# A transformer block with a top-k similarity matrix: parts of its front stage on TensorE, GpSimd and ScalarE

### Which function is being tuned?

```python
sim = einsum("bhnd,bhmd->bnm", Q, K) / (sqrt(d) * H)      # from ctx, (4, 256, 256)
threshold = top_k(sim, 76)[0][:, :, -1:]                  # k = int(256 * 0.3)
A = sigmoid(sim) * (sim >= threshold)
A = (A + swapaxes(A, -1, -2)) * 0.5
x = x + (1 - gamma) * layernorm(x) + gamma * A            # gamma = sigmoid(gamma_raw)
x = x + experts(layernorm(x))                             # router: sigmoid(ln @ router_w), best of 8
```

### What does the change do?

- The sum of adj and its transpose is accumulated in PSUM by TensorE: for each half one matmul of the identity with adj, and two with adj as the stationary operand in place of transposes. VectorE reads the sum from PSUM.
- For batches 0 to 2 GpSimd selects the values (`selected`) and normalises the updated x; batch 3 stays on VectorE.
- The first statistics of tiles 2 to 7 come from ScalarE: a copy with an accumulated sum, then a square about the mean with an accumulated sum. GpSimd scales both. Tiles 0 and 1 stay on VectorE.
- m8 is doubled, so that VectorE can go on while GpSimd reads the threshold; the buffer asum goes.

```diff
@@ -111,9 +110,12 @@
         ones = sb("ones", [P, P])
         onesb = sb("onesb", [P, P], BF16)
         zero = sb("zero", [P, D])
-        m8 = sb("m8", [P, 2, 8])
+        m8 = sb("m8", [P, 2, 2, 8])
         spare = sb("spare", [P, 1])
         stats = sb("stats", [P, T, 6])
+        sums = sb("sums", [P, T])
+        sqs = sb("sqs", [P, T])
+        nmean = sb("nmean", [P, T])
         mv = sb("mv", [P, T, 2])
         rstd = sb("rstd", [P, T])
         veps = sb("veps", [P, T])
@@ -190,7 +192,7 @@
         names = """x_in0 x_in1 ctx_in w0_in gam_in router_in rope_k_in wkr_in w1q_in kcq_in wo_in kckv_in
             gate_in up_in down_in zero_out ident_ok masks_ok kvr_ok ctxT_ps ctxT_ok g_ps g_ok uT_ps uT_ok
             sim_ps sim_ok sig_ok kvrT_ps kvrT_ok a_ps a_ok wkr_zero wrT_ps wrT_ok fold_ps fold_ok woT_ps woT_ok m_ps m_ok
-            gam_ok adj_ok adjT_ps stat_ok base_ok x1_ok stat1_ok rstd_ok ln_ok
+            gam_ok kth_ok adj_ok asum_ps stat_ok xsum_ok xmean_ok xsq_ok base_ok x1_ok stat1_ok rstd_ok ln_ok
             lnT_ps lnT_ok logit_ps route_ok onehot_ok rank_ps pos_ok slot_ok scat_out
             xs_in0 xs_in1 xs_in2 xsT_ps xsT_ok gate_ps up_ps silu_ok hid_ok hidT_ps hidT_ok y_ps ys_ok wst_ok ys_out0 ys_out1
             yg_in0 yg_in1 yg_in2 yg_in3 yg_in4 yg_in5 yg_in6 yg_in7 rope_q_in stat2_ok rstd2_ok ln2_ok ln2T_ps ln2T_ok
@@ -360,7 +362,8 @@
 
             def base(b):
                 for t in (2 * b, 2 * b + 1):
-                    pool.wait_ge(S["stat_ok"], t + 1)
+                    if b == 0:
+                        pool.wait_ge(S["stat_ok"], t + 1)
                     link(pool, "pool_step", n, inv_std(t))
                     link(pool, "pool_step", n, pool.tensor_scalar(ln_sb[:, t, :], x_sb[:, t, :], mv[:, t, 0:1],
                                                                   rstd[:, t:t + 1], ALU.subtract, ALU.mult))
@@ -368,11 +371,33 @@
                     pool.tensor_tensor(x_sb[:, t, :], x_sb[:, t, :], ln_sb[:, t, :], ALU.add).then_inc(S["base_ok"], 1)
 
             base(0)
+            pool.wait_ge(S["xsum_ok"], T - 2)
+            pool.tensor_scalar(nmean[:, 2:T], sums[:, 2:T], -1.0 / D, None, ALU.mult).then_inc(S["xmean_ok"], 1)
+            pool.tensor_scalar(mv[:, 2:T, 0], sums[:, 2:T], 1.0 / D, None, ALU.mult)
+            pool.wait_ge(S["xsq_ok"], T - 2)
+            link(pool, "pool_step", n, pool.tensor_scalar(mv[:, 2:T, 1], sqs[:, 2:T], 1.0 / D, None, ALU.mult))
+
+            def selected(b):
+                pool.wait_ge(S["kth_ok"], 2 * b + 2)
+                pool.wait_ge(S["sig_ok"], b + 1)
+                for t in (2 * b, 2 * b + 1):
+                    kth = (TOPK - 1) % 8
+                    link(pool, "pool_step", n, pool.tensor_scalar(adj[:, t, :], sim[:, t, :], m8[:, b % 2, t % 2, kth:kth + 1], None, ALU.is_ge))
+                    pool.tensor_tensor(adj[:, t, :], adj[:, t, :], sig[:, t, :], ALU.mult).then_inc(S["adj_ok"], 1)
+
             for b in range(B):
                 if b + 1 < B:
                     base(b + 1)
+                    selected(b)
                 pool.wait_ge(S["stat1_ok"], 2 * b + 2)
-                inv_std(2 * b, 2).then_inc(S["rstd_ok"], 1)
+                ins = inv_std(2 * b, 2)
+                if b == B - 1:
+                    ins.then_inc(S["rstd_ok"], 1)
+                else:
+                    link(pool, "pool_step", n, ins)
+                    for t in (2 * b, 2 * b + 1):
+                        pool.tensor_scalar(ln_sb[:, t, :], x_sb[:, t, :], mv[:, t, 0:1], rstd[:, t:t + 1],
+                                           ALU.subtract, ALU.mult).then_inc(S["ln_ok"], 1)
 
             pool.wait_ge(S["zero_out"], 16)
             pool.wait_ge(S["pos_ok"], 1)
@@ -436,10 +461,18 @@
             act.wait_ge(S["sim_ok"], T)
             for b in range(B):
                 act.activation(sig[:, 2 * b:2 * b + 2, :], sim[:, 2 * b:2 * b + 2, :], ACT.Sigmoid).then_inc(S["sig_ok"], 1)
+            for t in range(2, T):
+                act.wait_ge(S[f"x_in{t // 4}"], 16)
+                act.activation(ln3[:, t, :], x_sb[:, t, :], ACT.Copy, accum_out=sums[:, t:t + 1]).then_inc(S["xsum_ok"], 1)
             act.wait_ge(S["kvrT_ps"], 1)
             for i in range(2):
                 for rows in (LO, HI):
                     act.copy(kvrT[rows, 512 * i:512 * i + 512], ps[i][0:DC, :]).then_inc(S["kvrT_ok"], 1)
+            act.wait_ge(S["xmean_ok"], 1)
+            for t in range(2, T):
+                act.activation(ln3[:, t, :], x_sb[:, t, :], ACT.Square, bias=nmean[:, t:t + 1], accum_out=sqs[:, t:t + 1])\
+                   .then_inc(S["xsq_ok"], 1)
+
             def router(b):
 
                 act.wait_ge(S["lnT_ps"], b + 1)
@@ -636,58 +669,59 @@
                 link(dve, "dve_step", n, dve.bn_stats(stats[:, t, :], x_sb[:, t, :]))
                 dve.bn_aggr(mv[:, t, :], stats[:, t, :]).then_inc(S[done], 1)
 
-            for t in range(T):
-                if t % 4 == 0:
-                    dve.wait_ge(S[f"x_in{t // 4}"], 16)
+            dve.wait_ge(S["x_in0"], 16)
+            for t in range(2):
                 moments(t, "stat_ok")
 
             def top_k(b):
 
                 dve.wait_ge(S["sim_ok"], 2 * b + 2)
-                if b:
-                    dve.wait_ge(S["adj_ok"], 2 * b)
+                if b >= 2:
+                    dve.wait_ge(S["adj_ok"], 2 * b - 2)
                 at = [None, None]
+                m8b = m8[:, b % 2]
                 for r in range(ROUNDS):
                     for i in range(2):
                         if at[i]:
                             dve.wait_ge(S["dve_step"], at[i])
                         src = sim[:, 2 * b + i, :] if r == 0 else left[:, i, :]
-                        dve.max(out=m8[:, i, :], in_=src).then_inc(S["dve_step"], 1)
+                        ins = dve.max(out=m8b[:, i, :], in_=src)
+                        if r == ROUNDS - 1 and b < B - 1:
+                            ins.then_inc(S["kth_ok"], 1)
+                            continue
+                        ins.then_inc(S["dve_step"], 1)
                         n[0] += 1
                         at[i] = n[0]
                     if r < ROUNDS - 1:
                         for i in range(2):
                             dve.wait_ge(S["dve_step"], at[i])
                             src = sim[:, 2 * b + i, :] if r == 0 else left[:, i, :]
-                            dve.match_replace(out=left[:, i, :], in_to_replace=m8[:, i, :], in_values=src,
+                            dve.match_replace(out=left[:, i, :], in_to_replace=m8b[:, i, :], in_values=src,
                                               imm_value=LOWEST).then_inc(S["dve_step"], 1)
                             n[0] += 1
                             at[i] = n[0]
 
                     if b and r == 5:
                         new_x(b - 1)
-                    if b and r == 8:
-                        normalize(b - 1)
-                dve.wait_ge(S["sig_ok"], b + 1)
-                for i in range(2):
-                    dve.wait_ge(S["dve_step"], at[i])
-                    t = 2 * b + i
-                    kth = (TOPK - 1) % 8
-                    dve.scalar_tensor_tensor(out=adj[:, t, :], in0=sim[:, t, :], scalar=m8[:, i, kth:kth + 1],
-                                             in1=sig[:, t, :], op0=ALU.is_ge, op1=ALU.mult).then_inc(S["adj_ok"], 1)
+                if b == B - 1:
+                    for i in range(2):
+                        dve.wait_ge(S["dve_step"], at[i])
+                    dve.wait_ge(S["sig_ok"], b + 1)
+                    dve.wait_ge(S["adj_ok"], 2 * b)
+                    for i in range(2):
+                        t = 2 * b + i
+                        kth = (TOPK - 1) % 8
+                        dve.scalar_tensor_tensor(out=adj[:, t, :], in0=sim[:, t, :], scalar=m8b[:, i, kth:kth + 1],
+                                                 in1=sig[:, t, :], op0=ALU.is_ge, op1=ALU.mult).then_inc(S["adj_ok"], 1)
 
             def new_x(b):
 
-                dve.wait_ge(S["adjT_ps"], b + 1)
+                dve.wait_ge(S["asum_ps"], b + 1)
                 dve.wait_ge(S["base_ok"], 2 * b + 2)
                 dve.wait_ge(S["gam_ok"], 2)
-                dve.wait_ge(S["adj_ok"], 2 * b + 2)
                 for i in range(2):
                     t = 2 * b + i
-                    link(dve, "dve_step", n, dve.tensor_tensor(asum[:, i, :], ps[adjT_bank(b)][:, i * N:(i + 1) * N], adj[:, t, :], ALU.add))
-                for i in range(2):
-                    t = 2 * b + i
-                    dve.scalar_tensor_tensor(out=x_sb[:, t, :], in0=asum[:, i, :], scalar=gam[:, 3:4],
+                    dve.scalar_tensor_tensor(out=x_sb[:, t, :], in0=ps[adjT_bank(b)][:, i * N:(i + 1) * N], scalar=gam[:, 3:4],
                                              in1=x_sb[:, t, :], op0=ALU.mult, op1=ALU.add).then_inc(S["x1_ok"], 1)
                 for i in range(2):
                     t = 2 * b + i
@@ -695,7 +729,7 @@
```

(12 more changed lines are left out.)

### What does the profiler show before the change?

The page is one execution under the profiler, slowest core; times in us unless marked ns, Lnnn a source line. Parts: engine busy times, 40 slices in busy tenths (PEclk is TensorE's granted clock), DMA queues, the critical chain, the costliest instruction groups (busy, mean ns, idle before and its releaser), DMA issues.

```text
span 501.5 us, 7796 instructions
## 1 busy us (share of the span) xinstructions
PE 416.5 (83%) x2562; PEld 282.7 (56%) x2566; DVE 343.8 (69%) x854; ACT 248.9 (50%) x653; POOL 152.6 (30%) x246
## 2 busy tenths in 40 slices
PE   5878833219999991679999999999999999889974
PEld 2476623103444440556777777777777776666742
DVE  3999997314444433657777888888888885658774
ACT  3456710102222321016756666666666666657883
POOL 6956421230000005445333334444433331101100
PEclk9999975559999996789999999999999999999996
DMA  6973669740111103700000000000000000000001
GB/s 207 310 204 133 247 216 357 231 143 12 43 45 51 33 23 94 252 0 2 0 1 2 0 2 1 1 1 1 2 1 1 1 1 1 2 0 1 23 25 38
DMA packets 33478, 33.95 MB, mean 68 GB/s; under 512 B 10656, under 2 KB 28320, under 8 KB 33184
## 3 DMA queue, kind: packets, MB, share of 16 engines
q1 hardware_dynamic: 32672, 31.37, 19.7%
q0 software_dynamic: 768, 2.10, 1.2%
HBM read 28.22 MB, written 5.24 MB: 67 GB/s over the span
## 4 chain that ended last, share of the span: by engine, by line
PE 67%; DVE 20%; DMA 4%; issue 3%; ACT 3%; POOL 2%; SPq 0%; DVEq 0%; ACTq 0%; POOLq 0%
PE psum L1186 16%; PE psum L1122 13%; PE psum L1209 7%; PE psum L1198 6%; PE psum L1231 6%; DVE big L662 6%; PE psum L1219 5%; PE psum L1257 5%; DVE m L655 5%; PE psum L1327 2%; DMA big<-moe_out,pos 2%; PE psum L1144 1%; POOL moe_in L380 1%; PE psum L1336 1%; DVE stats L636 1%
## 5 line engine op out<-in xcount | busy, mean ns | idle before, releaser
L1186 PE MATMUL psum<-lnT,a_all 128*128 128x256 f32 x384 | 96.0, 402 | 5.8 <-DVE big L834 5.1
L1186 PEld LDWEIGHTS psum<-lnT,a_all 128*128 128x128 f32 x384 | 73.4, 198 | 27.2 <-issue 14.9
L834 DVE TENSOR_TENSOR big<-psum,rope_sb 128x768 f32<-128x768 f32 x64 | 58.2, 951 | 40.3 <-PE psum L1186 34.6
L399 POOL TENSOR_TENSOR big<-big 64x512 f32<-64x512 f32 x32 | 40.5, 1264 | 121.2 <-DVE big L834 121.1
L539 ACT ACTIVATE ln_sb<-psum,nmax 128x256 f32<-128x256 f32 x128 | 60.1, 481 | 16.5 <-DVE nmax L842 16.5
L851 DVE TENSOR_SCALAR ln_sb<-ln_sb,rsum 128x256 f32<-128x256 f32 x128 | 63.0, 551 | 1.1
L551 ACT COPY big<-psum 128x512 f32<-128x512 f32 x64 | 34.4, 589 | 43.4 <-PE psum L1219 43.4
L842 DVE TENSOR_REDUCE nmax<-psum 128x2 f32<-128x512 f32 x64 | 41.2, 685 | 5.8 <-PE psum L1209 5.5
L1122 PE MATMUL psum<-big,lnT 128*64 x96 | 44.9, 612 | 0.0
L400 POOL TENSOR_TENSOR big<-big 64x512 f32<-64x512 f32 x32 | 40.6, 1269 | 1.9
L1209 PE MATMUL psum<-kvrT,big 64*128 64x256 f32 x256 | 36.3, 402 | 0.5 <-ACT big L530 0.5
(11 more groups left out here) (191 smaller groups left out, 781.5 us busy)
## 6 DMA issues: line engine op xcount, KB each, us to landing
big<-in_L_ffn_gate_w_dram SPq DMA_DIRECT2D x1, 4096.0 KB, 14.8
big<-in_L_ffn_up_w_dram SPq DMA_DIRECT2D x1, 4096.0 KB, 14.3
big<-in_L_ffn_down_w_dram SPq DMA_DIRECT2D x2, 2048.0 KB, 8.5
big<-in_L_xattn_Wq_dram SPq DMA_DIRECT2D x1, 2048.0 KB, 13.2
big<-in_L_xattn_Wo_dram SPq DMA_DIRECT2D x1, 2048.0 KB, 10.3
big<-in_L_xattn_w_kc_q_dram SPq DMA_DIRECT2D x1, 1536.0 KB, 17.9
moe_in<-zero SPq DMA_DIRECT2D x1, 1536.0 KB, 6.7
ln_sb<-moe_in SPq DMA_DIRECT2D x12, 128.0 KB, 2.2
```

The costliest lines, as they stand in the source:

```text
L834: ins = dve.tensor_tensor(prod[:, s % 2, at, :], q, rope_sb[:, k], ALU.mult)
L1186: mm = pe.matmul(ps[j // 2][:, (j % 2) * N:(j % 2 + 1) * N], a_all[:, p, c, at:at + P], lnT[:, c, b * N:(b + 1) * N], start=(c == 0), stop ...
```

### How long did it take before?

| what | us |
|---|---|
| median time of three runs | 502.18 |
| time of the profiled execution | 503.0 |
| its span | 501.5 |
| VectorE busy, of the span | 343.8 |
| GpSimd busy, of the span | 152.6 |
| ScalarE busy, of the span | 248.9 |
| TensorE busy, of the span | 416.5 |
| start of the update of x (line 690), batch 0 | 35.74 |
| batch 1 | 54.17 |
| batch 2 | 72.59 |
| batch 3 | 83.07 |

### What did the forecast say?

The prediction took VectorE as the front stage's bound, with GpSimd becoming a serial link: updates at 49.0, 68.3 and 87.6 us, then 9.7 us to the last at 97.3, 14.2 late; 502.2 + 14.2 gives 516.4 us, range 510 to 523.

### What happened to the run time?

Slower: a run takes 3.7% more time than it did.

The changed kernel takes 521.72 us (median of four runs, 521.16 to 523.10) where the kernel before took 502.83 in the same runs: a ratio of 1.0374, 95% interval 1.0347 to 1.0401. It is 18.9 us slower.

A forecast was written before the change was run, and what follows sets the result against it.

The forecast's parts named there:

- The direction and the cause: Front stage: slower, chance 0.92, with GpSimd becoming a link between two batches, in program order.
- VectorE set the pace, and taking work off it would save some 9 us: Front stage: VectorE is the bound; the work taken off it would alone save some 9 us.
- Taking six tiles' statistics from VectorE: Start of the front stage: brings little, as the first sim tiles land almost when VectorE is now free.
- The statistics on ScalarE delay GpSimd: Before base of batch 1: ScalarE's sums, evictions and squares run from 25.3 to 35.0 us, and GpSimd follows.
- A base tile at 4.07 us and two selected tiles at 3.5: GpSimd between batches: base 8.1 us a batch, ending at 43.5 for batch 1; selection 3.5, to 47.0.
- TensorE's sum at 2.0 us a batch: After each selection: six matmuls rather than four of 273 ns add about 2 us before the update.
- the forecast 97.3: Start of the last update: 97.3 us rather than 83.07, 14.2 us late.
- 49.0 had been forecast: Start of the first update: 49.0 us, after GpSimd's selection to 47.0 and TensorE's 2 us.
- The delay is carried whole to the end: After the last update: router, scatter and experts hang on it, so its 14.2 us add to 502.2.
- the later loads of weights hide: After the front stage: down weights are loaded later, which roughly hides behind the late last update.
- The other side, 493 us: Front stage: ScalarE's statistics and GpSimd's chain keep ahead of VectorE, 9 us come off, 493 us; faster had chance 0.05.

### Why the prediction came out as it did

The forecast was 516 us with 510 to 523, slower; measured were 521.7. The direction and the cause held; the size was 5 us short, and one term of the sum was mis-sized by nearly half. Of these 5.3 us, 3.4 lie ahead of the last update, 1.3 behind it, and 0.6 in the kernel before, whose median was 502.83 us in these runs and not 502.2.

**The main cause.** GpSimd stands between two batches and does its work in program order: the base of the next batch, which nobody needs before the next update, and behind it the selection for which TensorE and VectorE wait. VectorE had the thresholds of batch 0 at about 24.9 us, the selection was done at 44.9, TensorE had the sum at 48.7, and the update began at 48.73 where it had begun at 35.74. With the selection put ahead of the base, and nothing else changed, the kernel took 505.0 us, a ratio of 1.0021 to the kernel before against 1.0374: between the two ratios lie 3.5%, some 17.7 of the 18.9 us, and they hang on the order of two calls. Some 3.4 us of them come by way of TensorE, whose first two sums of adj and its transpose then ran at full clock.

**VectorE set the pace, and taking work off it would save some 9 us.** VectorE's busy time fell by 11.5 us, but 28.1 us of waiting at the update took the place of the work. With the selection ahead of the base VectorE went from the first update to the second without a wait in 15.46 us rather than 18.43: 2.97 us a batch, or about 9 for three, so VectorE's work was rightly priced. With selection and normalisation back on VectorE its period was 17.5 us, which leaves the 0.9 us of the addition. Taking six tiles' statistics from VectorE brought only 0.4 us, as forecast: it now waits for the first similarities and starts its rounds at 11.20 rather than 11.62.

**The statistics on ScalarE delay GpSimd.** The estimate, with no row named for it, was 0.6 us for a sum or a square and an end at 35.0; a sum took 0.40 and a square 0.49 from start to start, and GpSimd went on at 33.02. Here the forecast was 2 us too late. With the statistics alone given back to VectorE the kernel took 511.2 us.

**A base tile at 4.07 us and two selected tiles at 3.5.** Measured 4.05 and 3.43 (41.42 to 44.85). The prices read from neighbouring rows held. The Trainium skill, page GPSIMD Engine Reference, section 4.1 Engine selection, gives VectorE for elementwise work on a tile, with GpSimd about twice as slow for two inputs and near line rate for one. For two inputs the trace is near it: GpSimd's multiplication took 0.72 us a tile, VectorE's fused instruction 0.44. For one input it differs, and the measurement decides: the normalisation of two tiles took 2.42 us on GpSimd against 0.72 to 1.15 on VectorE. The selection as a whole, two dependent instructions a tile on GpSimd and one fused on VectorE, took 3.43 us for two tiles against 0.88.

**The step that failed: TensorE's sum at 2.0 us a batch.** It took 3.8 us in three of four batches and 2.1 in the other. The price of 2.0 us fits TensorE at 2.4 GHz only. But the same change makes TensorE wait: it idled 6.74, 3.94 and 4.57 us ahead of those three sums, and the granted clock in them was 0.50; ahead of the fourth it idled 1.11 us and had 1.00. When the order was changed so that the first sum followed the query weights with no gap, it ran at full clock in 2.1 us. Three times 1.8 us make 5.4, less the 2 us that ScalarE gained: the last update came at 100.66 rather than the forecast 97.3. That the first update came at 48.73, where 49.0 had been forecast, is luck in part: GpSimd ended the selection 2.1 us before its forecast, and TensorE took 1.8 us more. The Trainium skill, page TensorE: Matmul & The Clock Gate, section What's actually happening, gives these two levels, 2.4 GHz warm and half of it cold. The trace agrees, with 1.00 and 0.50 in the four sums. With the transposes put back alone the kernel took 516.6 us, so the sum costs 5 to 6 us net.

**The delay is carried whole to the end, and the later loads of weights hide.** From the last update to the end it was 418.4 us before and 419.7 after. The first matmuls of the experts start 17.2 us later than before, when the last update was 17.6 later; they wait for the scatter and the reading back of the first slot, and no delay by the loads shows. The 1.3 us more were not in the sum. Part of it lies in TensorE's clock: in the first 6 us of the experts it was granted 0.51 where it had been 0.64, and the transposes behind the first group of matmuls came 8.3 us after the experts' start rather than 7.6. That was read from the traces and not tested by itself.

**The other side, 493 us.** The prediction named it as the way to a faster kernel: ScalarE's statistics and GpSimd's chain keep ahead of VectorE. They did not, and even with the selection first the kernel came to 505.0 us. Its trace shows two costs that stay; no run took both away. ScalarE's twelve instructions hold up the query weights, so that TensorE is free for the first sum at 38.6 us and not at 34.2 (with the statistics back on VectorE it was free at 34.65). And the last sum, for which VectorE waits, runs at half clock and takes 3.8 us where the transposes took 1.1.

### What carries over to other kernels?

- Work moved to an idle engine joins that engine's queue. Ask what stands ahead of it there and who waits behind it: GpSimd, busy for 32% of the span, set the pace of the front stage, since each batch had to pass through it.
- On such an engine put what others wait for ahead of what is needed a batch later. Here that exchange alone brought the kernel from 1.037 to 1.002 of its time before.
- Price TensorE's work after a new wait at the clock that the wait leaves, not at that of the rows before. Here the same matmuls took 2.1 us after 1.1 us of idle time and 3.8 us after 3.9 us or more.

### What did the runs show of the hardware?

- Four 128 x 128 f32 transposes took 0.60 us at full clock and 1.12 at half; the eight f32 records of 128 x 128 and four of 128 x 256 that form the sum took 2.1 and 3.8 us. An f32 matmul with the identity hasn't the price of a transpose. The four that replace the transposes took 0.9 us together at full clock and 1.7 at half (from the start of each group to the start of what follows), against 0.44 and 0.91 for the four transposes: about twice as much. The rest of the sum is the two matmuls that were added.
- Some instructions of VectorE and GpSimd ran longer side by side. Before the change VectorE's normalisation of two tiles took 1.15 us with GpSimd busy beside it and 0.72 with GpSimd idle, and GpSimd's tensor_scalar of the base took 1.63 instead of 1.23 us where VectorE's selection ran. VectorE's max took the same 0.74 us with GpSimd busy or idle.
- ScalarE's copy with an accumulated sum (128 x 256, from SBUF) came every 0.40 us, the square with a bias every 0.49, the reading of the accumulator (0.19) included. A tile needs both, 0.89 us, against 0.53 for VectorE's pair of statistics instructions.
